# A program of its own for the first chunk of a state-space block with a mixture of experts on Trainium2

## The chip, the cores and the metric

One core of a Trainium2 chip runs the whole kernel. Its engines are TensorE (PE, with its weight loads as PEld), VectorE (DVE), ScalarE (ACT), GpSimd (POOL) and SyncE (SP), which here only issues DMAs. The metric is the device time of one execution in microseconds (us), lower is better; a kernel's time is the median of its runs.

## The reference

A pre-norm block on x of 4 x 1024 tokens with 128 features, all fp32. First half: 8 heads, each a small selective state-space model (16 features in, 32 inner channels, state 16); second half: 8 experts with the two best of each token. The core of it, shortened:

```python
x = x + ssm(layernorm(x)); x = x + moe(layernorm(x))

xz = einsum('blhd,hde->blhe', xh, W_in); xin, z = split(xz)
xc = silu(conv_b + sum_j conv_w[..., j] * shifted_j(xin))       # 4 taps
dtr, B, C = split(einsum('blhd,hde->blhe', xc, W_xp))           # 1, 16, 16
dt = softplus(einsum('blhr,hrd->blhd', dtr, W_dt) + b_dt)
h_t = exp(dt_t * A) * h_{t-1} + dt_t * B_t * x_t;  y_t = h_t . C_t
out = einsum('blhe,hed->blhd', (y + Dp * xc) * silu(z), W_out)
```

## The kernel before, in words

The 4096 tokens are cut into 8 chunks of 512 (TOK). Two successive chunks make up one sequence, so every second chunk starts from the carry of the one before it. A chunk passes three stages: A (layer norm, projections, convolution, dt, B and C), the scan with its output product, and C (output projection, second norm, routing, experts). The stages of different chunks are overlapped by software: `step(ca, cb, cc, cd, par)` runs stage A of chunk `ca`, the scan of `cb` and stage C of `cc` and `cd`. Each engine has a `step` of its own, a loop over DI = 32 slots (one per pair of inner channel and half), and tables such as `PE_AT`, `ACT_AT`, `SP_AT` say in which slot each piece of work is issued. Engines run their instructions strictly in this order and wait on counting semaphores. `steps` (L294) calls `step(0, None, None, None, 0)` first: stage A of chunk 0 alone, with nothing to overlap; then `step(1, 0, ...)`, called step 1 below, in which chunk 0 is scanned while chunk 1 passes stage A.

Stage A, with the lines of the profile: VectorE takes the statistics (L780), GpSimd the inverse deviation and shift (L430, L432), ScalarE normalizes into `xn` (L477), TensorE transposes (L614), ScalarE copies to `xnT` (L472, L553). TensorE's `project` (L604) then does the products: the convolution is folded into the input weights, so that xin of half T (NT = 2 halves of 128 channels) is a sum of four products, one per tap (`wtap`); then the two halves of z (`win`), the dt-rank product (`wdtr`, L633), dt of T=0 and T=1 (`wdt`), C and B (`wbc`). All nine fill the same PSUM bank, `ps_ab[par]`, one after another: each waits until ScalarE or VectorE has taken out the one before it (L483 conv with its bias, L565 Silu to `xc`, L567 and L568 Silu of z, L573 dt-rank with a row of ones, L491 to L497 and L794 softplus in two parts to `val`). An fp32 product shows as two matmul records in the trace. GpSimd multiplies dt by x (L425).

`val` (dt and dt*x of two halves T) goes to DRAM (`spread_out`, L343), and `fetch` (L356) reads it back with each channel's row broadcast to the 16 states: 256 KB per row, two rows (dt and dt*x) per slot, AHEAD = 8 slots ahead. For each slot ScalarE makes the decay exp(dt*A) (L467, `decays`), VectorE the drive dt*x*B (L744) and the scan (L763), GpSimd the product with C (L399), and TensorE adds the products up into `ps_y` (L598). SP's order in step 0, by `SP_AT`: dt T=0 at slot 17, dt*x T=0 at 21, dt T=1 at 24, then the fetches of slots 0 to 7 in slots 24 to 31, with dt*x T=1 at 31.

Ahead of `steps`, SP loads x, then six small arrays under one semaphore, then the experts' weights (L320 to L332). VectorE builds the block-diagonal mixer weights (L946 to L972) and signals them together (`s_wmix`); TensorE waits for that before its first instruction, ScalarE for all six loads before its first table load:

```python
            act.wait_ge(s_w1, 16 * SMALL)                                # L457
            act.preload_act_table_set("natural_log_exp_and_others")      # L458
...
            pe.wait_ge(s_w1, 16 * SMALL)                                 # L587
            pe.wait_ge(s_wmix, 1)
```

## Time and profile before

| | |
|---|---|
| runs | 674.78, 675.42, 676.16 us; median 675.42 |
| the profiled execution | 671.86 us, span 670.1 us |
| busy | PE 83%, DVE 79%, ACT 66%, POOL 66% of the span |
| DMA | 152.53 MB, mean 228 GB/s |
| first fetch of rows, first scan | 42.32 us, 50.67 us after the span's start |

The span goes from the first to the last instruction. Busy shares are means over the whole span, in which the opening is a stage like none that follows: there, one chunk alone passes from engine to engine. A row of a timeline gives the start and the length of an instruction (or of several alike, xN), and in brackets how long its engine had been idle and what released it.

### The profile page before, as it was taken

The numbers are of one execution on the slowest core, as the hardware profiler recorded it, in microseconds if no ns is written. First come the engines' busy times: TensorE is split into PE (matmuls) and PEld (weight loads), VectorE is DVE, ScalarE is ACT, GpSimd is POOL, SyncE is SP. The second block draws the span as 40 slices with busy tenths as digits, with TensorE's granted clock in tenths as the row PEclk, the third lists the DMA queues.
The fourth block names the chain that finished last, engine by engine and source line by source line (L and its number), as shares of the span: only waits on it lengthen the run. The fifth ranks groups of instructions, "written<-read, shape, count | busy, mean of one in ns | idle before, by whom it ended". The sixth has DMA issues, their size and how long they took to land.

```text
span 670.1 us, 8681 instructions
## 1 busy us (share of the span) xinstructions
PE 555.0 (83%) x2448; PEld 271.1 (40%) x2448; DVE 531.8 (79%) x883; ACT 441.8 (66%) x870; POOL 443.7 (66%) x404
## 2 busy tenths in 40 slices
PE   1655653299999899999998999899999986799696
PEld 1212110142554355425552555345544543355364
DVE  4018879989999898998998999989989988984300
ACT  2434744367777887788679867787878774475254
POOL 0016658555897789777877888678967895587133
PEclk9966857596999899969999999889998997799699
DMA  7059999998999999999999998999999999890000
GB/s 213 0 145 258 251 271 316 282 229 237 237 274 280 236 285 334 242 220 258 285 271 259 263 341 257 233 230 278 298 249 222 290 284 271 229 241 1 16 1 16
DMA packets 93750, 152.53 MB, mean 228 GB/s; under 512 B 9902, under 2 KB 23366, under 8 KB 93702
## 3 DMA queue, kind: packets, MB, share of 16 engines
q1 hardware_dynamic: 93702, 151.98, 85.9%
q8 instruction: 19, 0.31, 0.2%
q14 instruction: 29, 0.24, 0.1%
HBM read 141.46 MB, written 10.49 MB: 227 GB/s over the span
## 4 chain that ended last, share of the span: by engine, by line
PE 42%; DVE 9%; ACT 8%; issue 3%; POOL 1%; DMA 1%; POOLq 0%; DVEq 0%; ACTq 0%
PE ps_c L675 11%; PE ps_c L656 11%; PE ps_y L598 5%; PE ps_ab L604 5%; DVE state L763 4%; PE ps_dr L656 3%; DVE ps_dr L744 2%; PE ps_ab L675 2%; PE ps_c L670 2%; ACT scaled L513 2%; ACT xn L477 1%; DMA rows<-spread 1%; ACT rows L467 1%; POOL rstdc L430 1%; PE ps_c L688 1%
## 5 line engine op out<-in xcount | busy, mean ns | idle before, releaser
L399 POOL TENSOR_TENSOR prod<-state,cmat 128x512 f32<-128x512 f32 x256 | 322.8, 1274 | 97.3 <-DVE state L763 85.1
L467 ACT ACTIVATE rows<-rows,neg_a 128x512 f32<-128x512 f32 x256 | 175.7, 720 | 38.8 <-DMA rows<-spread 38.5
L744 DVE TENSOR_TENSOR ps_dr<-rows,ps_ab 128x512 f32<-128x512 f32 x256 | 173.5, 678 | 15.3 <-PE ps_ab L604 8.8
L763 DVE TENSOR_TENSOR_SCAN state<-rows,carry,ps_dr 128x512 f32<-128x512 f32 x128 | 162.7, 1272 | 4.4 <-ACT rows L467 4.1
L763 DVE TENSOR_TENSOR_SCAN state<-rows,ps_dr 128x512 f32<-128x512 f32 x128 | 155.0, 1211 | 5.1 <-ACT rows L467 4.9
L656 PE MATMUL ps_c<-xn2T,w 128*128 128x512 f32 x224 | 131.0, 669 | 4.4 <-ACT hid L503 4.4
L675 PEld LDWEIGHTS ps_c<-w,hid 128*128 128x128 f32 x896 | 111.8, 191 | 35.6 <-issue 35.6
L675 PE MATMUL ps_c<-w,hid 128*128 128x128 f32 x896 | 122.6, 281 | 0.0
L503 ACT ACTIVATE hid<-ps_c,b 128x512 f32<-128x512 f32 x112 | 77.3, 690 | 64.8 <-PE ps_c L656 64.1
L442 POOL TENSOR_TENSOR acc<-scaled,acc 128x512 f32<-128x512 f32 x56 | 71.2, 1272 | 19.0 <-ACT scaled L513 17.2
L598 PE MATMUL ps_y<-prod,cst 128*32 128x512 f32 x512 | 77.7, 683 | 6.1 <-POOL prod L399 6.1
L513 ACT ACTIVATE scaled<-ps_c,gates 128x128 f32<-128x128 f32 x224 | 63.8, 368 | 15.8 <-PE ps_c L675 15.8
L604 PE MATMUL ps_ab<-xnT,wtap 128*128 128x512 f32 x128 | 62.7, 634 | 3.1 <-ACT cv L483 1.6
L656 PEld LDWEIGHTS ps_c<-xn2T,w 128*128 128x128 f32 x224 | 37.1, 203 | 40.1 <-issue 22.4
L425 POOL TENSOR_TENSOR val<-val,xc 128x512 f32<-128x512 f32 x16 | 20.3, 1268 | 34.3 <-DVE val L794 34.3
L604 PE MATMUL ps_ab<-xc,wbc 128*128 128x512 f32 x64 | 35.4, 681 | 7.8 <-DVE val L794 7.1
L794 DVE SCALAR_TENSOR_TENSOR val<-ps_ab,soft 128x512 f32<-128x512 f32 x16 | 11.0, 687 | 38.4 <-ACT soft L497 38.4
L604 PEld LDWEIGHTS ps_ab<-xnT,wtap 128*128 128x128 f32 x128 | 24.6, 203 | 36.8 <-issue 27.1
L483 ACT ACTIVATE cv<-ps_ab,chn 128x512 f32<-128x512 f32 x16 | 11.0, 686 | 39.9 <-PE ps_ab L604 39.9
L614 PE MATMUL ps_ab<-cst,xn 128*128 128x128 f32 x32 | 6.3, 332 | 37.0 <-ACT xn L477 24.1
L604 PE MATMUL ps_ab<-xnT,wdt 64*128 64x512 f32 x32 | 24.6, 859 | 12.0 <-ACT xnT L573 6.8
L430 POOL TENSOR_TENSOR rstdc<-varc,minus_half 128x4 f32<-128x4 f32 x8 | 8.1, 1016 | 38.1 <-DVE neg_mc L787 38.1
(102 smaller groups left out, 498.1 us busy)
## 6 DMA issues: line engine op xcount, KB each, us to landing
rows<-spread SPq DMA_DIRECT2D x512, 256.0 KB, 6.6
spread<-val SPq DMA_DIRECT2D x32, 256.0 KB, 6.6
xt<-x_in SPq DMA_DIRECT2D x8, 256.0 KB, 4.7
xres<-x_in SPq DMA_DIRECT2D x8, 256.0 KB, 6.3
block_out<-acc SPq DMA_DIRECT2D x8, 256.0 KB, 2.3
w<-w_in SPq DMA_DIRECT2D x1, 1024.0 KB
cw_b<-conv_w_in SPq DMA_DIRECT2D x1, 512.0 KB, 3.8
cst<-consts_in SPq DMA_DIRECT2D x1, 158.0 KB, 2.6
```

What stands on the lines that cost most here:

```text
L399: pool.tensor_tensor(prod[:, n_mod(i), :], state[:, n_mod(i), :], cmat[:, par, :], ALU.mult).then_inc(s_pr, 1)
L425: pool.tensor_tensor(val[:, 1, T, :], val[:, 0, T, :], xc[:, par, T, :], ALU.mult).then_inc(s_dx, 1)
L442: pool.tensor_tensor(acc[:, :, :], scaled[e % 2][:, :, :], before[:, :, :], ALU.add).then_inc(s_ad, 1)
L467: act.activation(rows[:, 0, i % AHEAD, :], rows[:, 0, i % AHEAD, :], ACT.Exp, scale=neg_a[:, d:d + 1]).then_inc(s_de, 1)
L503: act.activation(hid[:, e % 2, half, :], hidden_bank(c, half)[:, :], ACT.Relu, bias=b1[:, 2 * e + half:2 * e + half + 1]).then_inc(s_re1, 1)
L513: op = act.activation(scaled[e % 2][:, t, :], out_bank(c, e)[:, t * P:(t + 1) * P], ACT.Copy, scale=gates[:, t, e:e + 1])
L598: mm = pe.matmul(ps_y[32 * s:32 * s + 32, :], ysel[:, q, :], prod[:, n_mod(NS * g + s), :], start=False, stop=(q == NQ - 1))
L604: mm = pe.matmul(bank[:, :], a, b, start=(j == 0), stop=(j == len(weights) - 1))
L656: pe.matmul(hidden_bank(c, half)[:, :], w1[:, e, half * P:(half + 1) * P], xn2T[:, :], start=True, stop=True).then_inc(s_l1, 1)
L675: mm = pe.matmul(bank[:, t * P:(t + 1) * P], hid[:, e % 2, half, t * P:(t + 1) * P], w2[:, e, half, :], start=False, stop=(t == TT - 1 and ...
L744: dve.tensor_tensor(ps_dr[i % DRB][:, :], rows[:, 1, i % AHEAD, :], ps_ab[par][:, :], ALU.mult).then_inc(s_dr, 1)
L763: dve.tensor_tensor_scan(state[:, n_mod(i), :], rows[:, 0, i % AHEAD, :], ps_dr[i % DRB][:, :], initial, ALU.mult, ALU.add).then_inc(s_h, 1)
```

## The change

Step 0 is replaced by a function `opening` on each engine, written out in order and without slots. The small loads are split into three that the projections need (constants, input weights, convolution weights; semaphore `s_w0`) and three that they don't, and the mixer weights are signalled in three parts. ScalarE loads the Silu table at once, without a wait, and normalizes. VectorE clears one tile, and TensorE multiplies it five times (`BEFORE`) into `ps_y`, before it waits for anything else. Each product of chunk 0 has a bank of its own, borrowed from later stages: `ps_dr` for the two tap sums and dt T=0, `ps_c` for dt T=1 and C, `ps_y` and `ps_ab[1]` for z, `ps_ab[0]` for transposes, rank and B. Silu reads the tap sums in PSUM with the bias of the convolution (no copy to `cv`); the dt-rank is taken out by VectorE; z is only copied, and its Silu is done in step 1, next to that of chunk 1. dt*x of chunk 0 is made by VectorE. SP writes dt and dt*x of T=0, fetches slots 0 to 7, and only then writes T=1. Chunk 1 gets a few waits for the borrowed banks and buffers.

```diff
+BEFORE = 5
...
             sp.dma_start(xt[:, :, :], x[0:TOK, :].rearrange("(t p) c -> p t c", p=P)).then_inc(s_x, 16)
-            sp.dma_start(cst[:, :], consts).then_inc(s_w1, 16)
+            sp.dma_start(cst[:, :], consts).then_inc(s_w0, 16)
+            sp.dma_start(win_c[:, :], w_in).then_inc(s_w0, 16)
+            sp.dma_start(cw_b[:, :, :], cw.rearrange("(k c) -> k c", k=TAPS).partition_broadcast(P)).then_inc(s_w0, 16)
             sp.dma_start(chn[:, :], chan).then_inc(s_w1, 16)
-            sp.dma_start(win_c[:, :], w_in).then_inc(s_w1, 16)
-            sp.dma_start(cw_b[:, :, :], cw.rearrange("(k c) -> k c", k=TAPS).partition_broadcast(P)).then_inc(s_w1, 16)
...
+            def opening():
+
+                sp.wait_ge(s_xn, TT)
+                load(xt, 1, s_x)
+                for w in range(2):
+                    spread_out(0, w, 0, 0)
+                for i in range(AHEAD):
+                    fetch(0, i, 0)
+                for w in range(2):
+                    spread_out(0, w, 1, 0)
...
-            act.wait_ge(s_w1, 16 * SMALL)
-            act.preload_act_table_set("natural_log_exp_and_others")
-            act.activation(pos_a[:, :], alog[:, :], ACT.Exp).then_inc(s_apos, 1)
...
+            def opening():
+
+                act.preload_act_table_set("silu_and_others")
+                act.wait_ge(s_rs, 2)
+                normalize(xt, rstd, shift, xn, s_xn)
+                act.wait_ge(s_ta, 1)
+                act.activation(xnT[:, 0, TAPS - 1:], ps_ab[0][:, :], ACT.Copy).then_inc(s_xnT, 1)
+                act.activation(xnT[:, 1, 0:TAPS - 1], ps_ab[0][:, TOK - TAPS + 1:], ACT.Copy)
+                act.wait_ge(s_w1, 16 * SMALL)
+                for T in range(NT):
+                    act.wait_ge(s_ta, 2 + T)
+                    act.activation(xc[:, 0, T, :], ps_dr[T][:, :], ACT.Silu,
+                                   bias=chn[:, C_CB + T:C_CB + T + 1]).then_inc(s_xc, 1)
+                act.preload_act_table_set("natural_log_exp_and_others")
+                act.activation(pos_a[:, :], alog[:, :], ACT.Exp).then_inc(s_apos, 1)
+                for T, (v, part) in enumerate(((ps_dr[2], soft[:, :]), (ps_c[0], cv[:, 1, :]))):
+                    act.wait_ge(s_ta, 6 + T)
+                    act.activation(part, v[:, :], ACT.Abs).then_inc(s_spa, 1)
...
+                act.wait_ge(s_ta, 8)
+                act.activation(cmat[:, 0, :], ps_c[1][:, :], ACT.Copy).then_inc(s_c, 1)
+                for T, bank in enumerate((ps_y, ps_ab[1])):
+                    act.wait_ge(s_ta, 5 + 4 * T)
+                    act.activation(sz[:, 0, T, :], bank[:, :], ACT.Copy).then_inc(s_z, 1)
+                for i in range(LOOK - 1):
+                    decays(0, i)
...
                         if i == ACT_AT["silu"]:
                             act.wait_ge(s_ta, 9 * ca + 5)
+                            if ca == 1:
+                                act.wait_ge(s_z, 2)
+                                for T in range(NT):
+                                    act.activation(sz[:, 0, T, :], sz[:, 0, T, :], ACT.Silu).then_inc(s_sz, 1)
...
-            pe.wait_ge(s_w1, 16 * SMALL)
-            pe.wait_ge(s_wmix, 1)
...
+            def opening():
+
+                pe.wait_ge(s_zero, 1)
+                for _ in range(BEFORE):
+                    pe.matmul(ps_y[:, :], prod[:, 0, 0:P], prod[:, 0, :], start=True, stop=True)
+                pe.wait_ge(s_w0, 16 * PROJ)
+                pe.wait_ge(s_xn, TT)
+                for t in range(TT):
+                    mm = pe.transpose(ps_ab[0][:, t * P:(t + 1) * P], xn[:, t, :], ident)
+                mm.then_inc(s_ta, 1)
+                shifted_in = [xnT[:, 0, k:k + TOK] for k in range(TAPS)]
+                xcs = [xc[:, 0, T, :] for T in range(NT)]
+                pe.wait_ge(s_wmix, 1)
+                pe.wait_ge(s_xnT, 1)
+                for T in range(NT):
+                    project([wtap2[:, k, T, :] for k in range(TAPS)], shifted_in, ps_dr[T])
+                pe.wait_ge(s_wmix, 2)
+                pe.wait_ge(s_xc, 2)
+                for T in range(NT):
+                    mm = pe.matmul(ps_ab[0][32 * T:32 * T + 32, :], wdtr[:, T, :], xcs[T], start=True, stop=True)
+                mm.then_inc(s_ta, 1)
+                project([win2[:, 2, :]], [xnT[:, 0, TAPS - 1:]], ps_y)
+                pe.wait_ge(s_dtr, 1)
+                project([wdt2[:, 0, :]], [cv[0:64, 0, :]], ps_dr[2])
+                project([wdt2[:, 1, :]], [cv[0:64, 0, :]], ps_c[0])
+                pe.wait_ge(s_wmix, 3)
+                project([wbc2[:, 0, T, :] for T in range(NT)], xcs, ps_ab[0], s_b)
+                project([wbc2[:, 1, T, :] for T in range(NT)], xcs, ps_c[1])
+                project([win2[:, 3, :]], [xnT[:, 0, TAPS - 1:]], ps_ab[1])
...
+            def opening():
+
+                dve.wait_ge(s_ta, 4)
+                dve.tensor_scalar(cv[0:64, 0, :], ps_ab[0][0:64, :], cst[0:64, K_ONE:K_ONE + 1], None, ALU.add
+                                  ).then_inc(s_dtr, 1)
+                for T, (v, part) in enumerate(((ps_dr[2], soft[:, :]), (ps_c[0], cv[:, 1, :]))):
+                    dve.wait_ge(s_spa, 3 * T + 3)
+                    dve.scalar_tensor_tensor(out=val[:, 0, T, :], in0=v[:, :], scalar=0.0, in1=part,
+                                             op0=ALU.max, op1=ALU.add).then_inc(s_dt, 1)
+                    dve.wait_ge(s_dt, T + 1)
+                    dve.tensor_tensor(val[:, 1, T, :], val[:, 0, T, :], xc[:, 0, T, :], ALU.mult).then_inc(s_dx, 1)
+                    if T == 0:
+                        dve.wait_ge(s_apos, 1)
+                        dve.tensor_scalar(neg_a[:, :], pos_a[:, :], -1.0, None, ALU.mult).then_inc(s_aneg, 1)
+                drives(0, 0, 0)
+
             dve.memset(minus_half[:, :], -0.5).then_inc(s_half, 1)
+            dve.memset(prod[:, 0, :], 0.0).then_inc(s_zero, 1)
             first_stats()
```

On VectorE the mixer weights follow in the order taps (`s_wmix` 1), dt-rank and dt (2), B, C, skip and output (3).

## Rows read from the trace of the kernel before

**Rows 1.** The chain that ended last: shares of the span by engine.
```profile
PE 42%; DVE 9%; ACT 8%; issue 3%; POOL 1%; DMA 1%; POOLq 0%; DVEq 0%; ACTq 0%
```

**Rows 2.** Timeline of 0 to 14 us: start us, length us, what.
```profile
2.24 0.43 SPq L323 DMA_DIRECT2D win_c<-w_in_in  x1
...
3.42 0.87 DVE L780 BATCH_NORM_STATS2 st<-xt 128x6 f32<-128x128 f32 x4 [2.55 <-DMA xt<-x_in]
...
6.23 0.20 POOL L432 TENSOR_TENSOR shift<-neg_m,rstd 128x4 f32<-128x4 f32 x1
7.53 1.28 ACT L458 ACT_TABLE_LOAD   x1 [7.53 <-DMA alog<-a_log_in]
...
7.68 0.62 DVE L946 TENSOR_TENSOR win<-win_c,cst 128x512 f32<-128x512 f32 x1
...
8.33 1.43 DVE L951 TENSOR_TENSOR wtap<-cw_b,win 128x256 f32<-128x256 f32 x4
...
8.96 1.63 ACT L477 ACTIVATE xn<-xt,shift,rstd 128x128 f32<-128x128 f32 x4
...
12.91 1.09 PE L614 MATMUL ps_ab<-cst,xn 128*128 128x128 f32 x4 [12.91 <-DVE wout L972]
```

**Rows 3.** Timeline of 14 to 31.5 us.
```profile
14.74 5.10 PE L604 MATMUL ps_ab<-xnT,wtap 128*128 128x512 f32 x8 [0.75 <-ACT xnT L472]
...
20.62 3.70 PE L604 MATMUL ps_ab<-xnT,wtap 128*128 128x512 f32 x8 [0.78 <-ACT cv L483]
...
29.74 0.57 ACT L568 ACTIVATE sz<-ps_ab 128x512 f32<-128x512 f32 x1
...
30.37 1.10 PE L633 MATMUL ps_ab<-xc,wdtr 128*32 128x512 f32 x4 [2.33 <-ACT sz L568]
```

**Rows 4.** Timeline of 32 to 52 us.
```profile
32.37 2.07 PE L604 MATMUL ps_ab<-xnT,wdt 64*128 64x512 f32 x2 [0.89 <-ACT xnT L573]
...
36.42 0.69 DVE L794 SCALAR_TENSOR_TENSOR val<-ps_ab,soft 128x512 f32<-128x512 f32 x1 [23.37 <-ACT soft L497]
...
37.20 1.26 POOL L425 TENSOR_TENSOR val<-val,xc 128x512 f32<-128x512 f32 x1 [30.76 <-DVE val L794]
...
41.98 3.41 PE L604 MATMUL ps_ab<-xc,wbc 128*128 128x512 f32 x4 [2.74 <-DVE val L794]
...
42.32 8.95 SPq L356 DMA_DIRECT2D rows<-spread  x14
...
50.67 1.22 DVE L763 TENSOR_TENSOR_SCAN state<-rows,ps_dr 128x512 f32<-128x512 f32 x1
```

**Rows 5.** Timeline of 332 to 372 us, PE: the same product in a later chunk.
```profile
363.46 1.12 PE L604 MATMUL ps_ab<-xnT,wdt 64*128 64x512 f32 x2 [0.94 <-ACT xnT L573]
```

**Rows 6.** DMA of 0 to 60 us: busy tenths in 40 slices; issues, KB, us to landing.
```profile
DMA  0789999985100000000000000440489999999999
...
spread<-val SPq DMA_DIRECT2D x4, 256.0 KB, 2.0
...
cw_b<-conv_w_in SPq DMA_DIRECT2D x1, 512.0 KB, 3.8
```

**Rows 7.** Window in the opening: busy us of each engine, granted clock, DMA share, GB/s.
```profile
44.00:45.40 1.40, 1.39 (x3) 0.18 (x1) 0.00 (x0) 0.00 (x0) 0.00 (x0) 0.68 1.02 301
```

**Rows 8.** Windows in step 1, same columns.
```profile
62.00:92.00 30.00, 19.77 (x59) 4.75 (x57) 24.12 (x27) 17.93 (x28) 17.89 (x18) 0.78 1.07 252
92.00:122.00 30.00, 11.68 (x34) 3.05 (x34) 27.63 (x38) 12.84 (x19) 18.55 (x18) 0.67 1.06 311
```

**Rows 9.** Timeline of step 1, DVE: a drive that waits for its row.
```profile
92.19 0.69 DVE L744 TENSOR_TENSOR ps_dr<-rows,ps_ab 128x512 f32<-128x512 f32 x1 [1.75 <-DMA rows<-spread]
```

**Rows 10.** The cores: span and mean granted clock.
```profile
core 0: 670.1 us, clock 0.898
```

**Rows 11.** The chain that ended last, in order of time: two pieces, one pair of steps apart.
```profile
287.04 1.28 ACT L565
...
426.92 1.28 ACT L565
```

More of the change, by code:

```diff
@@ L270, in build @@
         R_STEPS = 17
-        SMALL = 6
+        PROJ = 3
+        SMALL = 3
         FFN = 6
@@ L292, in build, with steps @@
         block = ctx.enter_context(nc.Block())
-        def steps(eng, step):
-            step(0, None, None, None, 0)
+        def steps(eng, opening, step):
+            opening()
             step(1, 0, None, None, 1)
@@ L385, in step @@
                     sp.wait_ge(s_out, 16 * n_chunks)
-            steps(sp, step)
+            steps(sp, opening, step)
         @block.gpsimd
@@ L452, in _ @@
             pool.wait_ge(s_half, 1)
-            steps(pool, step)
+            steps(pool, opening, step)
         @block.scalar
         def _(act):
-            act.wait_ge(s_w1, 16 * SMALL)
-            act.preload_act_table_set("natural_log_exp_and_others")
-            act.activation(pos_a[:, :], alog[:, :], ACT.Exp).then_inc(s_apos, 1)
             def decays(c, i):
@@ L482, in conv_out @@
                 act.wait_ge(s_ta, 9 * c + 1 + T + 1)
+                if c == 1 and T == 1:
+                    act.wait_ge(s_dt, 2)
                 act.activation(cv[:, T, :], ps_ab[par][:, :], ACT.Identity,
@@ L581, in step @@
                             a_copy(cmat[:, par, :], 8, ca, par, s_c)
-            steps(act, step)
+            steps(act, opening, step)
         @block.tensor
         def _(pe):
-            pe.wait_ge(s_w1, 16 * SMALL)
-            pe.wait_ge(s_wmix, 1)
             def y_group(c, g, par):
@@ L732, in _ @@
             wout2 = wout[:, :, :, :].rearrange("p t h i -> p t (h i)")
-            steps(pe, step)
+            steps(pe, opening, step)
         @block.vector
@@ L942, in _ @@
             dve.memset(minus_half[:, :], -0.5).then_inc(s_half, 1)
+            dve.memset(prod[:, 0, :], 0.0).then_inc(s_zero, 1)
             first_stats()
-            dve.wait_ge(s_w1, 16 * SMALL)
             dve.memset(ones[:, :], 1.0)
+            dve.memset(xnT[:, 0, 0:TAPS - 1], 0.0)
+            for T in range(NT):
+                dve.memset(wdtr[:, T, H:32], 0.0)
+            dve.wait_ge(s_w0, 16 * PROJ)
             dve.tensor_tensor(win[:, :, :], win_c[:, :].unsqueeze(2).to_broadcast([P, 4 * DT, H]),
@@ L947, in _ @@
                               head_of_in.unsqueeze(1).to_broadcast([P, 4 * DT, H]), ALU.mult).then_inc(s_half, 1)
-            dve.memset(xnT[:, 0, 0:TAPS - 1], 0.0)
             dve.wait_ge(s_half, 2)
             for k in range(TAPS):
-                dve.tensor_tensor(wtap[:, k, :], cw_b[:, k, :],
-                                  win[:, 0:2 * DT, :].rearrange("p m h -> p (m h)"), ALU.mult)
+                tap = dve.tensor_tensor(wtap[:, k, :], cw_b[:, k, :],
+                                        win[:, 0:2 * DT, :].rearrange("p m h -> p (m h)"), ALU.mult)
@@ new lines, in _ @@
+            tap.then_inc(s_wmix, 1)
+            dve.wait_ge(s_w1, 16 * SMALL)
+            for T in range(NT):
+                dve.tensor_scalar(wdtr[:, T, 0:H], head_of_ch, wxp[:, T, 0:1], None, ALU.mult)
+                dve.tensor_tensor(wdt[:, T, :, :],
+                                  wdt_b[:, 0, T * P:T * P + P].rearrange("p (d h) -> p d h", h=H),
+                                  cst[0:64, K_HM3:K_HM3 + H].unsqueeze(1).to_broadcast([64, DT, H]), ALU.mult
+                                  ).then_inc(s_wdt, 1)
+                dve.wait_ge(s_wdt, T + 1)
+                bias_row = dve.scalar_tensor_tensor(out=wdt[:, T, :, :].rearrange("p d h -> p (d h)"),
+                                                    in0=wdt_b[:, 1, T * P:T * P + P],
+                                                    scalar=cst[0:64, K_ONE:K_ONE + 1],
+                                                    in1=wdt[:, T, :, :].rearrange("p d h -> p (d h)"),
+                                                    op0=ALU.mult, op1=ALU.add)
@@ L976, in _ @@
             last.then_inc(s_wmix, 1)
-            dve.wait_ge(s_apos, 1)
-            dve.tensor_scalar(neg_a[:, :], pos_a[:, :], -1.0, None, ALU.mult).then_inc(s_aneg, 1)
-            dve.wait_ge(s_aneg, 1)
             dve.memset(pick[:, :, :], 0.0).then_inc(s_ad, 1)
-            steps(dve, step)
+            steps(dve, opening, step)
 def n_mod(i):
```

36 lines of the change are left out of this document (19 added, 17 removed).

## The prediction, made before the changed kernel was run

> **What bounds the kernel now.** I read the views in this order: the chain of waits over the span, the timeline of the first 51 us, and then the stretch behind it, to see whether time won at the start is handed on.
>
> The chain lies on TensorE for 42% of the span [rows 1], but that is the work of the later steps; the change does not touch it. What it touches is the opening, and the timeline shows it to be one serial thread in which every engine mostly waits. ScalarE does nothing until the last small load has landed, at 7.53, then loads a table, and only then normalizes, from 8.96, though the shift was there at 6.43; TensorE's transposes start at 12.91, behind the last mixer weight, which they don't need [rows 2]. The eight tap matmuls of T=0 (two records per fp32 product) take 5.10 us and those of T=1 3.70, with a ScalarE copy between them because both fill one PSUM bank; the dt-rank product only starts at 30.37, after four more steps of that kind and a table load [rows 3]. From there each product waits for the one before it to be evacuated, at half speed (2.07 us for a dt product against 1.12 later on [rows 4, 5]); the first val is written at 37.11, and the first fetch of rows leaves SP at 42.32, behind the spread of the second half T=1 [rows 4]. The first scan starts at 50.67. So the opening is 50.7 us, of which the first fetch is the hinge: rows can't come before it.
>
> **The change, part by part.** I follow the new thread to the first fetch, with durations from the rows.
>
> 1. *Start.* ScalarE's wait for all small loads goes, its first table load of 1.28 lies beside the load of x, and normalizing starts behind the shift, 6.45, and takes 1.63: xn at 8.1 [rows 2]. The tap weights wait for three loads instead of six. cw_b moves one place up in SP's queue, to the issue at 2.24 [rows 2], and lands 3.8 later [rows 6], at 6.05; win 0.62 and the taps 1.43 [rows 2] end at 8.1. They are needed at 9.6, so this is covered by 1.5 us; if the load came 2 us later it would cost 0.5.
>
> 2. *Zeros.* The memset is bounded by nothing below and by the 0.62 of a 512-element product above [rows 2]; VectorE stands idle for 2.55 us there, until x lands at 3.42 [rows 2], so either is free. TensorE then starts five zero products at about 1.4. The trace has no matmul on zeros, so I price them as tap products: 5 x 2 records. The 5.10 of the first tap group against the 3.70 of the next [rows 3] says that the clock rose some 2.8 us into it (1.4 lost, at half speed), 4.6 after the transposes began; the products from 41.98 [rows 4] reached the high level at about 44.9, as the window's 0.68 between 0.50 and 1.00 says [rows 7], 2.9 after. A product is 0.85 at the high level (3.70/4 with its fill [rows 3]) and 1.71 at the low. Rising at 4.3 to 6.0, the five end at 7.1 to 8.0, before xn; never rising, at 9.9. I take no cost, and 1.8 as the upper bound.
>
> 3. *Products up to xc.* Transposes 1.09 at the low level [rows 2], so some 0.6 at the high, copy to xnT about 0.65 with its hand-overs: taps from 9.6. With a bank each, both groups run back to back: 3.70 and 3.4 (eight more records at the same pace), to 16.75, and T=0's Silu lies beside T=1's taps. Silu straight from PSUM is 0.57 [rows 3], and a 512-column instruction elsewhere up to 0.69; I take 0.7. The dt-rank product starts at 17.5, where it started at 30.37. The conv copies, both z products, their Silus and one table load are off this thread.
>
> 4. *dt.* Rank product 1.10 [rows 3]; its evacuation on VectorE 0.69 (also out of PSUM, as val is [rows 4]) with z's product in another bank beside it, and 0.2 for two hand-overs; dt0's product 1.12 at the high level [rows 5] instead of 2.07; softplus on ScalarE 1.98, from that product's end at 34.44 to val's start at 36.42 [rows 4]; val 0.69 [rows 4]. 17.5 + 1.1 + 0.9 + 1.1 + 2.0 + 0.7 gives val at 23.3, where it was 37.1. The second table load, 1.28, and the Exp of 32 columns, under 0.6, lie beside the rank and dt products: from 17.5 to 19.4 at most, needed at 20.6. With 1.2 us to spare they cost nothing; a load of twice the length would cost 0.1.
>
> 5. *dt\*x and SP.* dt*x on VectorE is a 512-element fp32 product, 0.62 to 0.69 instead of GpSimd's 1.26 [rows 4]; val and product of T=0 take 1.4 us together, and ScalarE needs 2.0 for T=1's softplus meanwhile, so T=1 isn't held up. The spread lands 2.0 after its issue [rows 6], so the first fetch leaves at 23.3 + 2.0 = 25.3 instead of 42.32: **17.0 us earlier**, 13.8 of it from the products and 3.2 because T=0's rows no longer queue behind T=1's dt. C, B and z1 run to about 25 on TensorE, before the first rows can be there (before, the first scan came 8.35 us after the first fetch [rows 4]).
>
> 6. *What is given back.* SP now issues T=1's two spreads behind all 16 fetches. Before, one of them went out ahead of the rows, in the time in which the first rows were still under way; now both lie in the stream. In the stretch from 62 to 92 the DMA engines are full at 252 GB/s [rows 8], so 256 KB more in front of the ninth pair of rows is 1.04 us. In that stretch the drives wait for rows, by 1.75 us at 92.19 [rows 9], so it is paid: 16.0 is left. (Row 16 needs those spreads; by the same rate they land at about 46, and the ninth scan lets its fetch go at some 52, at 2 us a scan.) Two Silus of z, 2 x 0.57 [rows 3], move into step 1 between its table loads, and the decays queue behind them; the 1.75 us of waiting for rows hides them. Uncovered they would cost 1.15. The new waits on banks in chunk 1 I cost at nothing: what they wait for is done by 27, before step 1 begins.
>
> At the stream a page speaks another way. The Trainium skill (DMA: Bandwidth & Descriptors, Bandwidth, "Where 436 GB/s comes from") puts the limit of HBM traffic at about 358 GB/s per core; an estimate by it is 0.73 us for 256 KB, and by it rows would no longer bound that stretch. By 252 GB/s the sum is 16.0, by the page's figure 17.0. The trace disagrees with it in that stretch, and the first rival tells where it comes nearer.
>
> **The sum.** The profiled execution took 671.86 us (its span is 670.1). Minus 16.0 that is 655.9. It lies 0.5% under the median of the three runs shown, 675.42, so I take the 16.0 off the median: **659.4 us**. Bounds: 17.0 kept whole and another 1 from a quicker Silu and evacuation give 657.4; zeros at 1.8 and Silus at 1.15 uncovered give 662.4.
>
> **Rivals.**
>
> *Rows don't bound step 1.* In the second half of that step the same engines, as full, carry 311 GB/s [rows 8]: a pair of 512 KB in 1.69 us, and VectorE is busy for 27.63 of the 30 us, so rows are hardly its limit there. If T=0's rows come at that rate too, T=1's spread hides and all 17.0 is kept: 658.4. Against it: chunk 0's first rows are the same transfers from the same places as before.
>
> *The zeros do not keep the clock up* (either zero operands don't raise it, or it falls again before the taps). Place: the taps from 9.6. For it: no row shows such products, and TensorE is idle most of the time between the last zeros and the first tap. Against it: the clock stayed high over the single waits of 0.8 us between the products of the opening [rows 3]. If it only falls, the first group costs 5.10 instead of 3.70, gain 14.6; if it never rose, the zeros end at 9.9 and the transposes at 11.0, the taps at 20.3 instead of 16.75: gain 12.5. Time 661 to 663.
>
> *Step 1 takes back more*: Silus, the second spread (1.04 more) and a late chunk-1 dt on SP's queue all uncovered: 16.0 - 1.15 - 1.04 - 1.5, time 663. For it: each moved piece lies in front of something in a strict queue. Against: the 1.75 us that VectorE waits there anyway.
>
> *Nothing lands*: something in step 1 is dated from launch and not from the first fetch. Against it: the DMA engines are empty from the twelfth to the twenty-fifth slice of 1.5 us, 16.5 to 37 [rows 6], so nothing of the launch reaches past it. 675.
>
> *Slower: the later steps fall to a lower clock.* Place: TensorE's part of the chain, 42% of 670.1 = 281 us, at a mean granted clock of 0.898 [rows 1, 10]. All steps now begin 16 us earlier against whatever the clock follows. If its mean fell to x there, they grow by 281 x (0.898/x - 1); from x = 0.85 that eats the whole gain (15.9), and at 0.84 the time is 679. Against it: the same table load of the same step of two successive pairs comes at 287.04 and 426.92 [rows 11], 139.88 apart; the pace belongs to the work, not to the date.
>
> **How the numbers follow.** Forecast 0.66, rows that don't bound 0.08, clock 0.14, more given back 0.08, nothing 0.015, slower 0.025. About 0.2% (1.35 us) is what a measurement of this kernel can tell from no change; the first four cases all lie far below it, so faster 0.96, same 0.015, slower 0.025. The range goes from 656.0 (the lower bound, less 1.4 for the spread of the median, as the three runs spread by 1.38) to 665.0 (the rivals of 663 with the same spread and a little for the two together).
>
> **What would show it.** Right: xn ending near 8.1, no ScalarE piece between the two tap groups, dt-rank at 17 to 18, first spread near 23.3, first fetch near 25.3, first scan near 33.7 (25.3 + 8.35), and the end 16 earlier. Tap groups of over 5 us show the clock rival; a wait for rows in step 1 that is shorter than before while decays are late shows the Silus. A first scan at 34 with an end earlier by under 10 us would prove wrong that the opening is handed on; a first fetch after 30 would break the sum itself.

## The result, and the profile after

The changed kernel takes 655.69 us (median of 4 runs, 650.05 to 657.62), the kernel before, beside it, 675.79 (4 runs, 674.78 to 676.79): ratio 0.9689, 95% interval 0.9623 to 0.9755. That is faster, as forecast, by 20.1 us where 16.0 were predicted, and 0.3 under the range's low end of 656.0. Beside each later experiment the kernel before ran again; its fast runs (a few were in a slower state) have a median of 672.1 each time.

The timeline of the changed kernel's opening answers [rows 2 to 4] (start us, length us, what):

```profile
0.73 1.28 ACT L554 ACT_TABLE_LOAD   x1 [0.73 <-PEq L1137]
...
1.48 6.80 PE L704 MATMUL ps_y<-prod 128*128 128x512 f32 x10 [1.48 <-DVE prod L1041]
...
6.59 1.65 ACT L492 ACTIVATE xn<-xt,shift,rstd 128x128 f32<-128x128 f32 x4 [4.58 <-POOL shift L451]
...
7.63 1.43 DVE L1052 TENSOR_TENSOR wtap<-cw_b,win 128x256 f32<-128x256 f32 x4
...
8.38 0.63 PE L708 MATMUL ps_ab<-cst,xn 128*128 128x128 f32 x4
...
9.79 7.11 PE L654 MATMUL ps_dr<-xnT,wtap 128*128 128x512 f32 x16 [0.78 <-ACT xnT L558]
...
17.77 1.05 PE L719 MATMUL ps_ab<-xc,wdtr 128*32 128x512 f32 x4 [0.87 <-ACT xc L563]
...
19.80 1.12 PE L654 MATMUL ps_dr<-cv,wdt 64*128 64x512 f32 x2
...
22.92 0.69 DVE L1031 SCALAR_TENSOR_TENSOR val<-ps_dr,soft 128x512 f32<-128x512 f32 x1 [3.31 <-ACT soft L573]
...
23.64 0.69 DVE L1034 TENSOR_TENSOR val<-val,xc 128x512 f32<-128x512 f32 x1
...
25.70 10.22 SPq L360 DMA_DIRECT2D rows<-spread  x16
...
34.31 1.22 DVE L845 TENSOR_TENSOR_SCAN state<-rows,ps_dr 128x512 f32<-128x512 f32 x1
```

The new thread is there almost to the date: xn ends at 8.24 (predicted 8.1), the taps start at 9.79 (9.6) and run as one block, the dt-rank product starts at 17.77 (17.5), val ends at 23.61 (23.3), the first fetch leaves at 25.70 (25.3), the first scan starts at 34.31 (33.7). The zeros' ten records take 6.80 us: at the low level they would take ten times 0.85, so the clock rose under them.

The cores, and step 1 in windows (us; busy of PE, PEld, DVE, ACT, POOL; granted clock; DMA share; GB/s), answer [rows 10] and [rows 8]:

```profile
core 0: 648.2 us, clock 0.923
```

```profile
45.00:75.00 30.00, 19.97 (x55) 5.22 (x58) 23.64 (x28) 19.02 (x29) 16.08 (x16) 0.73 1.07 257
75.00:105.00 30.00, 13.99 (x42) 3.12 (x34) 27.54 (x39) 12.47 (x19) 20.45 (x19) 0.67 1.07 290
```

The first stretch is full at 257 GB/s, as it was at 252, and the 358 of the Trainium skill (DMA: Bandwidth & Descriptors, Bandwidth, "Where 436 GB/s comes from") is reached in neither stretch: the trace still disagrees with it as a price for these rows.

The lead of the changed kernel over the one before, from the starts of the same scans in the two profiled runs, is 16.6 us at the first fetch, 16.36 at the first scan, 15.52 at the first scan of chunk 1 (123.10 to 107.58), then 17.1, 17.0, 19.2, 20.1, 22.0 and 22.0 at those of chunks 2 to 7, and 21.9 at the end (670.1 to 648.2). So in these two profiles the opening gave the predicted 16, and some 6 us came **in later steps, whose program the change does not touch**. Windows over one of the stretches in which the lead grows, between the first scans of chunks 3 and 4, show how; first the kernel before, then the changed one on the same work, 17 us earlier:

```profile
286.00:290.00 4.00, 3.77 (x22) 1.64 (x20) 2.83 (x4) 3.97 (x7) 3.30 (x3) 1.00 1.08 251
290.00:294.00 4.00, 2.69 (x5) 0.64 (x6) 3.93 (x11) 3.34 (x5) 2.54 (x2) 0.58 1.04 238
294.00:298.00 4.00, 4.00 (x8) 0.70 (x10) 3.79 (x12) 2.95 (x7) 2.28 (x2) 0.50 1.11 253
298.00:302.00 4.00, 4.00 (x17) 1.28 (x10) 3.88 (x6) 2.60 (x5) 2.78 (x4) 0.64 0.52 130
```

```profile
269.00:273.00 4.00, 3.80 (x22) 1.64 (x20) 2.83 (x4) 3.97 (x7) 3.33 (x3) 1.00 1.07 246
273.00:277.00 4.00, 2.17 (x6) 0.44 (x6) 3.93 (x11) 3.97 (x7) 2.55 (x2) 1.00 0.92 248
277.00:281.00 4.00, 3.18 (x12) 0.75 (x12) 3.79 (x12) 4.00 (x9) 2.26 (x2) 1.00 1.08 254
281.00:285.00 4.00, 3.56 (x20) 2.63 (x21) 3.97 (x7) 2.64 (x6) 2.79 (x3) 1.00 0.55 141
```

In the first lines the engines' busy times are alike to a few hundredths. Then comes a stretch in which TensorE has little to do (five or six records in 4 us); before, the granted clock is at 0.58 in that line and at 0.50 and 0.64 in the two behind it, where the work is dense again; after, it stays at 1.00. The dt-rank product in it shows the price, first before, then after:

```profile
290.54 1.85 PE L633 MATMUL ps_ab<-xc,wdtr 128*32 128x512 f32 x4 [0.76 <-ACT sz L568]
```

```profile
273.56 1.05 PE L685 MATMUL ps_ab<-xc,wdtr 128*32 128x512 f32 x4 [0.77 <-ACT sz L619]
```

What was open, then: whether the later steps' 6 us belong to the change, and whether the opening is worth 16.

### The profile page after: what moved, and what is told of

Same layout as the page of the kernel before. It is cut to its first block and busy times, and to the rows that moved or that the text cites. A ratio compares the mean times of both kernels' runs of the same rounds, so it can differ in the third digit from the quotient of the medians.

```text
span 648.2 us, 8703 instructions
## 1 busy us (share of the span) xinstructions
PE 543.4 (84%) x2458; PEld 270.6 (42%) x2458; DVE 533.9 (82%) x887; ACT 439.4 (68%) x867; POOL 441.6 (68%) x402
## 5 line engine op out<-in xcount | busy, mean ns | idle before, releaser
L738 PE MATMUL ps_c<-xn2T,w 128*128 128x512 f32 x224 | 124.8, 640 | 8.4 <-ACT hid L520 8.4
L648 PE MATMUL ps_y<-prod,cst 128*32 128x512 f32 x512 | 75.0, 661 | 5.6 <-POOL prod L414 5.6
L654 PE MATMUL ps_ab<-xnT,wtap 128*128 128x512 f32 x112 | 54.8, 634 | 1.5 <-ACT cv L500 0.8
L738 PEld LDWEIGHTS ps_c<-xn2T,w 128*128 128x128 f32 x224 | 35.6, 195 | 39.1 <-ACT hid L520 23.0
L654 PEld LDWEIGHTS ps_ab<-xnT,wtap 128*128 128x128 f32 x112 | 21.5, 203 | 30.9 <-issue 24.0
L752 PE MATMUL ps_c<-b_split,sel_e 24*128 24x512 bf16 x56 | 21.5, 384 | 13.5 <-ACT scaled L530 10.5
L654 PE MATMUL ps_ab<-xc,wbc 128*128 128x512 f32 x60 | 30.9, 640 | 1.8 <-DVE val L876 1.8
L500 ACT ACTIVATE cv<-ps_ab,chn 128x512 f32<-128x512 f32 x14 | 9.6, 686 | 31.3 <-PE ps_ab L654 31.3
L648 PEld LDWEIGHTS ps_y<-prod,cst 128*32 128x32 f32 x512 | 10.4, 112 | 48.8 <-issue 25.6
L752 PEld LDWEIGHTS ps_c<-b_split,sel_e 24*128 24x128 bf16 x56 | 5.1, 90 | 54.9 <-ACT scaled L530 31.3
```

The source lines that it names most:

```text
L648: mm = pe.matmul(ps_y[32 * s:32 * s + 32, :], ysel[:, q, :], prod[:, n_mod(NS * g + s), :], start=False, stop=(q == NQ - 1))
L654: mm = pe.matmul(bank[:, :], a, b, start=(j == 0), stop=(j == len(weights) - 1))
L738: pe.matmul(hidden_bank(c, half)[:, :], w1[:, e, half * P:(half + 1) * P], xn2T[:, :], start=True, stop=True).then_inc(s_l1, 1)
L752: pe.matmul(bank[:, :].rearrange("p (t d) -> p t d", t=TT), sel_e[:, e, :], b2_split[:, :].unsqueeze(1).to_broadcast([3 * E, TT, P]), star ...
```

## The experiments

Two theories. **Clock**: the opening is worth about 16; whatever more is gained or lost comes from the clock, which in the light stretches of later steps falls or stays, and does so differently from one run of the same program to the next. **Schedule**: the new order itself gains over 20. The extra products below write sums that nothing reads (they go into banks that the next product starts afresh), and no experiment leaves work of the reference out.

### The changed kernel again, unchanged

No edit.

> The changed kernel again, unchanged. Theory P (clock): the opening is worth 16 us, and the rest of the 20 us is the TensorE clock falling or staying up in a light stretch of the later steps, which differs from run to run. Then the five runs spread over some 7 us (650 to 658) and each run's span goes with its mean clock, about 3 us for 0.01. Theory Q (schedule): the earlier start itself shortens later steps; then runs agree within 2 us and span does not go with the clock.

Measured: 651.69 us (6 runs, 648.31 to 656.13), ratio 0.9727 (0.9673 to 0.978). Its profiled run took 656.13, span 654.3, clock 0.906: the same program as the profile above, 6.1 us longer. Up to chunk 2's first scan the two differ by 1.5 (179.64 against 178.17); behind it by 2.1, 3.4, 4.3 and 6.3 at chunks 3 to 6. So 6 us of that size come and go without any change of the program. Spans go with the mean clock only in part. In the first comparison's four runs they are 648.2 at 0.923, 652.2 at 0.905, 655.5 at 0.898 and 655.8 at 0.896; but the six runs here include 648.5 at 0.905, 649.3 and 653.4 at 0.902, and 654.3 at 0.906. A straight line through the twelve runs of the changed kernel (two come further below) does fall by the expected 3 us for 0.01, but single runs lie up to 3 us off it: the clock is not all that moves the span.

### A product more in each light stretch, in both kernels

One dense product before the first hidden product of each step (in a second kernel, two), in the changed kernel:

```
                 if (e, half) == (0, 0):
                     pe.wait_ge(s_x2T, c + 1)
+                    for _ in range(1):
+                        pe.matmul(ps_c[0][:, :], ident, xn2T[:, :], start=True, stop=True)
```

> The changed kernel with one extra dense product on TensorE (into a bank that the next product overwrites) in the light stretch of every step, between routing and the first expert product. Theory P: if one is enough to hold the clock, all runs lie together near 648 to 651 with a mean clock of 0.92 or more; if not, as the changed kernel plus up to 0.9 us per step, 656 to 663. Theory Q: no gain, 656 to 663.

> The same with two extra products. Theory P: the clock holds more surely, spread under 3 us, mean clock 0.92 or more, time 649 to 656 (each product is 0.85 us in eight steps, partly in an idle gap of 0.76). Theory Q: 662 to 670.

and the same edit, with one product, in the kernel before:

> The kernel before with the one extra product per step. Theory P: if the clock is held, it gains what the changed kernel gains by the same filler and more, since its runs lie with the clock down: 664 to 668, and it stands 15 to 17 us above the changed kernel with filler, which is the opening alone. Theory Q: 675 to 682, still 20 above.

Measured: 650.36 (648.64 to 652.01) with one, 653.18 (648.65 to 654.54) with two, 668.84 (12 runs, 663.95 to 673.11) in the kernel before, ratio 0.9965 (0.9931 to 1.0). One product is worth 1.3 us to the changed kernel (651.69 to 650.36, inside its spread) and 3.3 to the one before (672.12 to 668.84; 2.4 by the ratio, whose interval ends at nothing); a second adds nothing, and its runs spread by 5.9, where under 3 was expected. With one product each, the two kernels stand 18.5 apart: more than the 15 to 17 that the clock theory named, less than the 20 of the other. In the profiles of that pair the later steps run almost alike. The lead, from scan starts:

| us | first scan | chunk 1 | 2 | 3 | 4 | 5 | 6 | 7 | span |
|---|---|---|---|---|---|---|---|---|---|
| before, one product | 53.62 | 124.60 | 195.62 | 264.50 | 333.56 | 401.53 | 470.96 | 539.11 | 664.8 |
| after, one product | 33.76 | 106.94 | 177.81 | 246.62 | 315.39 | 383.64 | 452.89 | 520.39 | 646.8 |
| lead | 19.9 | 17.7 | 17.8 | 17.9 | 18.2 | 17.9 | 18.1 | 18.7 | 18.0 |

In this pair the lead stands still from chunk 1 on: the later steps hand the opening's gain on whole and add nothing. That speaks for the clock and against the schedule there. How much the opening gives, one pair does not tell. Here it is 17.7, with 2.2 us of a larger lead given back inside chunk 0. But the kernel with two products has the same program up to chunk 1's first scan, and its profile has that scan at 103.40: against it the lead there would be 21.2.

### Without the zeros

This and the next three start from the changed kernel with one product.

```
-BEFORE = 5
+BEFORE = 0
```

> The changed kernel with the one-product filler, without the five zero products. If the zeros hold the clock for the taps: the first tap group takes 5.1 to 5.9 us instead of 3.7, the first fetch leaves 1.4 to 2.5 us later (27.2 to 28.3 instead of 25.8), and the time is that much longer, 652 to 653 against 650.4. If TensorE's clock is up by then in any case, the first fetch stays at 25.8 or comes earlier.

Measured: 655.11 (4 runs, 652.9 to 660.22), 4.8 above the 650.36 with zeros. Timeline:

```profile
10.31 9.04 PE L654 MATMUL ps_dr<-xnT,wtap 128*128 128x512 f32 x16 [0.78 <-ACT xnT L558]
...
28.15 8.93 SPq L360 DMA_DIRECT2D rows<-spread  x14
```

The transposes take 1.09 instead of 0.63, the taps 9.04 instead of 7.11, and the fetch leaves 2.4 later (25.76 with zeros). So zeros do raise the clock, and it lives through the wait in front of the taps: the clock rival had a real mechanism, and the change is built so that it doesn't come to it. The medians differ by more than 2.4, but the four runs spread by 7.3, and the interval of the ratio (0.968 to 0.9838) overlaps the one with zeros (0.9655 to 0.9744): the later fetch is shown, its price in the total is not.

### Both of T=1's spreads ahead of the fetches

```
-                for w in range(2):
-                    spread_out(0, w, 0, 0)
+                for T in range(NT):
+                    for w in range(2):
+                        spread_out(0, w, T, 0)
                 for i in range(AHEAD):
                     fetch(0, i, 0)
-                for w in range(2):
-                    spread_out(0, w, 1, 0)
```

> The same kernel as a_fill1, with SP writing dt and dt*x of T=1 ahead of the 16 fetches, as the two of them that matter lay before. By my sum (the spread in the stream costs 1.04, behind the rows or ahead of them): first fetch 1.0 to 1.5 later, first scan 1 to 2 later, but the stretch of step 1 that waits for rows gets it back, so the scan of chunk 1 starts within 0.5 and the time within 1 of a_fill1. Rival: what counts is the first fetch, and the time is 1 to 2 longer.

Measured: 650.23 (648.72 to 652.08), no difference. The first fetch leaves at 26.78 instead of 25.76 and the first scan starts 1.3 later (35.06 for 33.76). Ahead of the eighth scan the kernel with one product waits 1.50 us for the ninth pair of rows, the pair in front of which the sum put the spreads; 0.4 of the 1.3 is left there (49.20 for 48.79), and from there the scans follow at 2.06 and 2.04 us, the pace of the rows. So in this pair the stream bounds that stretch, as the sum said, and an earlier first fetch is not worth its whole advance.

That chunk 1's first scan then comes at 106.96, against 106.94, is luck to that precision. With the same program up to there it comes at 103.40 with two products, and at 103.67 in the last experiment below; there the rows come at another rate. One window of step 1, first with one product, then in the last experiment (columns as above):

```profile
50.00:58.00 8.00, 7.31 (x28) 2.04 (x26) 7.13 (x8) 3.99 (x6) 4.98 (x5) 1.00 1.06 258
```

```profile
50.00:58.00 8.00, 7.31 (x28) 2.04 (x26) 7.64 (x10) 4.41 (x7) 3.63 (x5) 1.00 1.06 316
```

The DMA engines are full in both. At 316 GB/s the scans of slots 8 to 11 follow at 1.71 us, and no drive waits for a row. Over slots 8 to 13 three profiles of the changed kernel's variants have a pace of 1.80 to 1.87 us, and from chunk 0's first scan to chunk 1's they take 69.3 to 69.9; the nine others, with 2.04 to 2.16, take 71.6 to 76.9. So the rival by which rows don't bound fails in this pair and comes true in other runs. What sets the rate is not shown.

### dt*x of chunk 0 on GpSimd; one bank for both tap sums

```
-                    dve.wait_ge(s_dt, T + 1)
-                    dve.tensor_tensor(val[:, 1, T, :], val[:, 0, T, :], xc[:, 0, T, :], ALU.mult).then_inc(s_dx, 1)
...
+                for T in range(NT):
+                    pool.wait_ge(s_dt, T + 1)
+                    pool.tensor_tensor(val[:, 1, T, :], val[:, 0, T, :], xc[:, 0, T, :], ALU.mult).then_inc(s_dx, 1)
```

> The same kernel as a_fill1 with dt*x of chunk 0 on GpSimd (1.26 us) instead of VectorE (0.69). By my sum: the spread of dt*x T=0 0.6 later, the first fetch unchanged at 25.8 (it waits for dt alone), its second row 0.6 later, first scan 0.3 to 0.6 later, time within 0.6.

```
                 for T in range(NT):
-                    project([wtap2[:, k, T, :] for k in range(TAPS)], shifted_in, ps_dr[T])
+                    if T == 1:
+                        pe.wait_ge(s_xc, 1)
+                    project([wtap2[:, k, T, :] for k in range(TAPS)], shifted_in, ps_dr[0])
...
-                    act.activation(xc[:, 0, T, :], ps_dr[T][:, :], ACT.Silu,
+                    act.activation(xc[:, 0, T, :], ps_dr[0][:, :], ACT.Silu,
```

> The same kernel as a_fill1 with both tap sums in one PSUM bank, so that the second waits for the first Silu. By my sum: 0.8 us between the groups and the pipe's fill, first fetch 0.9 to 1.0 later (26.7), time 0.5 to 1.0 longer. If the bank is what the opening gained by, several us.

Measured: dt*x on GpSimd 650.34 (649.08 to 653.8), no difference in time. Its fetch leaves at 26.20, 0.44 late, but its taps already start 0.46 late (10.31 for 9.85), as the zeros ended at 9.09 there. Its first scan follows the fetch by 8.89, where the profiles with dt*x on VectorE have 8.00 to 8.81: a gain of that move is not shown. One bank: 654.15 (645.96 to 655.82), ratio 0.9694 (0.959 to 0.9797); its fetch leaves at 27.28, 1.5 late, of which 0.4 stand before the taps, which wait for their weights there; the two tap groups are 3.70 each with 0.84 between them. What the bank is worth in the total stays unclear at that spread.

### More Silus in step 1

The sum hid two moved Silus in step 1. Four more of them at the same place, on a table that is loaded there anyway, in the changed kernel with one product:

```
                                     act.activation(sz[:, 0, T, :], sz[:, 0, T, :], ACT.Silu).then_inc(s_sz, 1)
+                                for k in range(4):
+                                    act.activation(scratch[:, k, :], cst[:, 0:1].to_broadcast([P, TOK]), ACT.Silu)
```

> The same kernel as a_fill1 with four more Silus of 512 columns behind the two of z that the change moved into step 1 (2.3 to 2.5 us more on ScalarE between its table loads). My sum had the two moved ones hidden by 1.75 us of waiting for rows. If that is so, the four cost part of their time only: the scan of chunk 1 0.5 to 1.5 later. If nothing hides them, 2.4 later; if ScalarE has more room there than I saw, under 0.3.

Measured: 652.48 (651.36 to 654.02), 2.1 above 650.36, but the ratios, 0.9711 and 0.9699 with intervals of about 0.01, do not tell the two apart. The four lengthen ScalarE's block, the Silus between its two table loads, by 2.1 us. VectorE's timeline at the block's end, first without, then with the four:

```profile
65.92 1.22 DVE L847 TENSOR_TENSOR_SCAN state<-rows,ps_dr 128x512 f32<-128x512 f32 x1 [2.79 <-ACT rows L482]
```

```profile
70.02 1.22 DVE L850 TENSOR_TENSOR_SCAN state<-rows,ps_dr 128x512 f32<-128x512 f32 x1 [4.56 <-ACT rows L483]
```

This is the scan of slot 14. It waits 2.79 us for ScalarE's decay already without the four; in the kernel before, at 81.17, it waited 1.07. With them it follows slot 13's by 6.81 instead of 4.91, so 1.9 of the 2.1 are lost there. Behind the block ScalarE's decay of slot 20 waits for its row, first without, then with the four:

```profile
73.92 0.72 ACT L482 ACTIVATE rows<-rows,neg_a 128x512 f32<-128x512 f32 x1 [2.40 <-DMA rows<-spread]
```

```profile
76.86 0.72 ACT L483 ACTIVATE rows<-rows,neg_a 128x512 f32<-128x512 f32 x1 [1.24 <-DMA rows<-spread]
```

ScalarE's softplus for chunk 1 queues behind that decay, and slot 19's scan behind what VectorE makes of it. So with the four that scan follows slot 18's by 2.97 instead of 3.96, and 1.0 comes back. As far as one profile of each tells, that leaves 0.9 of the four, within the 0.5 to 1.5 expected if the wait for rows covers a part. Chunk 1's first scan itself comes 4.4 later (111.35 for 106.94), more than the Silus last; 2.2 of it stand at slot 13 already, ahead of the block, as the rows came more slowly in that run (2.16 us a scan for 2.04).

The two Silus that the change moved can be read in the same way, in four profiles each of the kernel before and the changed one (the other looks follow below). From slot 13's scan to slot 14's the mean grows from 3.62 to 4.83, by 1.2, which is their 1.15; from slot 18's to slot 19's, where the wait of [rows 9] stands between them, it falls from 5.72 to 3.89, by 1.8. So the two are paid where they stand, and the wait for rows behind them gives the time back, with the sign that the prediction named: a shorter wait for rows while decays are late. The two alone were not put back.

### The kernel before with its clock held in the opening

On the kernel before with one product: two, three and three extra products in the idle gaps ahead of the dt-rank, second dt and C products, the first of them:

```
                 if i == PE_AT["dtr"]:
+                    if isinstance(c, int) and c == 0:
+                        for _ in range(2):
+                            pe.matmul(ps_ab[1][:, :], ident, xnT[:, 0, TAPS - 1:], start=True, stop=True)
```

> The kernel before with the one-product filler per step and, in its opening, two or three extra dense products in each gap in which TensorE waits (ahead of the dt-rank, dt T=1 and C products), into a bank that is free then. If the clock is a part of what the opening gained: dt0, dt1 and C at the high level, first fetch 1.9 earlier than in the same run's serial chain would give (40.4 to 42.7), time 665 to 667 against 668.8 of b_fill1, and the rest, 15 to 16.5 above a_fill1, is the order and the banks. If the clock in the opening does not matter: 668 to 670.

Measured: 666.87 (657.81 to 669.62), 2.0 under 668.84; the ratios, 0.9885 (0.9819 to 0.9952) and 0.9965 (0.9931 to 1.0), lie further apart, but their intervals overlap. Timeline:

```profile
7.86 1.28 ACT L458 ACT_TABLE_LOAD   x1 [7.86 <-DMA alog<-a_log_in]
...
33.77 1.12 PE L604 MATMUL ps_ab<-xnT,wdt 64*128 64x512 f32 x2 [0.94 <-ACT xnT L573]
...
41.82 8.93 SPq L356 DMA_DIRECT2D rows<-spread  x14
```

The dt product is at 1.12, where [rows 4] and the kernel it is made from have 2.07. The fetch leaves 33.96 us after ScalarE's first table load, against 35.54 in that kernel (44.57 less 9.03). So some 1.6 us of the change's gain is the opening's clock, and the rest the new order and its banks: 16.5 (666.87 − 650.36) by the medians, with the reservation that the spreads are wide and that the extra products can themselves delay what stands behind them.

### Three looks more at the kernel before, two more at the changed one

No edits.

> The kernel before, profiled once more. Theory P2: its opening is not 50.7 us in every run, as its weights land 1.5 us earlier or later and its products run at whichever clock level is up: first fetch anywhere from 42.3 to 44.6, first scan 50.7 to 53.6, and dips of the clock in later steps in other places. Theory P1: the opening is fixed at 42.3 and 50.7 within 0.3, and only later steps differ.

> The kernel before, a third profile. If my profile's opening was the short end of a spread: first fetch 43 to 45.5, first scan 51.5 to 54. If the second one was the exception: 42.3 and 50.7 within 0.3.

> The kernel before, a fourth profile, with the same two possibilities as b_look2: first fetch 43 to 45.5 if the opening has a spread, 42.3 within 0.3 if not.

> The changed kernel, a third profile. First fetch 25.6 to 26.3 and first scan 33.7 to 34.6 as in all its kind so far; the scan of chunk 1 at 107 to 109; what comes behind it goes with the clock.

> The changed kernel, a fourth profile, expected as a_look2: first fetch 25.6 to 26.3, first scan 33.7 to 34.6, the scan of chunk 1 at 107 to 109.

Measured, in us, with the profiles already shown:

| | first fetch | first scan | chunk 1 | chunk 2 | chunk 7 | time |
|---|---|---|---|---|---|---|
| before | 42.32 | 50.67 | 123.10 | 195.29 | 543.23 | 671.86 |
| before, again | 45.30 | 53.75 | 128.48 | 199.21 | 546.23 | 675.91 |
| before, third | 43.70 | 51.95 | 124.30 | 195.00 | 542.08 | 670.52 |
| before, fourth | 43.76 | 52.19 | 127.04 | 197.69 | 544.93 | 672.45 |
| after | 25.70 | 34.31 | 107.58 | 178.17 | 521.22 | 650.05 |
| after, again | 26.18 | 34.33 | 109.09 | 179.64 | 527.47 | 656.13 |
| after, third | 26.11 | 34.67 | 109.13 | 179.92 | 526.37 | 655.03 |
| after, fourth | 25.98 | 34.79 | 106.42 | 178.32 | 522.49 | 651.23 |
| means apart | 17.8 | 17.6 | 17.7 | 17.8 | 19.7 | 19.6 |

The profile on which the prediction rested had the shortest opening of the kernel before of the four. The rows say why they differ: ScalarE's first table load, which waits for the last small load, started there at 7.53, and in the others at 8.17, 8.33 and 8.09; the first tap group took 5.10 there, and 6.73, 5.67 and 5.97 in the others, as the clock rose later in it; and the dt-rank product of the repeated run came at the low clock. Its fetch, at 45.30, lies past the 44.6 expected at most. The timeline of that run:

```profile
8.17 1.28 ACT L458 ACT_TABLE_LOAD   x1 [8.17 <-DMA alog<-a_log_in]
...
32.65 1.92 PE L633 MATMUL ps_ab<-xc,wdtr 128*32 128x512 f32 x4 [2.34 <-ACT sz L568]
...
45.30 8.29 SPq L356 DMA_DIRECT2D rows<-spread  x13
```

The changed kernel's fetch, whose xn does not wait for that load, lies within 0.5 us in its four. Further on it spreads too: the two last looks have the first scan at 34.67 and 34.79, just past the 34.6 expected, and chunk 1's at 109.13 and 106.42, on both sides of the expected 107 to 109. In the means of four the lead is 17.6 at chunk 0's first scan, 17.3 at slot 13, 16.1 behind ScalarE's block, 18.0 at slot 19 and 17.7 at chunk 1.

### A product more where TensorE waits at the end

If light stretches cost clock, those that are left are worth filling: in the last two chunks TensorE waits for the second norm with little beside it. On the changed kernel with one product:

```
                 if i == PE_AT["turn2"]:
+                    if is_last(c, 2):
+                        for _ in range(5 if is_last(c, 1) else 4):
+                            pe.matmul(ps_ab[0][:, :], ident, xnT[:, 0, TAPS - 1:], start=True, stop=True)
```

> The same kernel as a_fill1 with four and five extra dense products while TensorE waits for the second norm of the last two chunks, where the clock falls in every profile so far (0.50 over some 8 us each). If the dips are what they look like, the router and first expert products run at the high level there and the time falls by 3 to 5 us, to 645 to 648. If the waits around them set the time, no change, 650 to 651.

Measured: **643.83 us** (640.51 to 647.52), ratio 0.9584 (0.9535 to 0.9633), 6.5 under the kernel it was made from; it beats both. TensorE's timeline at the last turn, first without, then with the products:

```profile
601.97 1.11 PE L778 MATMUL ps_c<-cst,xn 128*128 128x128 f32 x4 [5.43 <-ACT xn L492]
...
604.32 1.88 PE L787 MATMUL ps_c<-wr,xn2T 128*128 128x8 f32 x8
...
607.90 5.81 PE L740 MATMUL ps_dr<-xn2T,w 128*128 128x512 f32 x10
```

```profile
593.45 4.46 PE L778 MATMUL ps_ab<-xnT,cst 128*128 128x512 f32 x10
...
599.05 0.66 PE L781 MATMUL ps_c<-cst,xn 128*128 128x128 f32 x4 [1.14 <-ACT xn L492]
...
600.72 1.06 PE L790 MATMUL ps_c<-wr,xn2T 128*128 128x8 f32 x8
...
602.58 4.83 PE L740 MATMUL ps_dr<-xn2T,w 128*128 128x512 f32 x10
```

An idle wait of 5.43 us becomes 4.46 us of products and 1.14 of wait; the turn falls from 1.11 to 0.66, the router's products from 1.88 to 1.06, the first hidden ones from 5.81 to 4.83. The spans' difference is 6.3 (646.8 to 640.5), the clocks are 0.927 and 0.944. At chunk 7's first scan the two profiles stand at 520.39 and 520.56, so all of it arises behind that scan, where the nine products lie (from 536.80 and from 593.45). That is more than the 3 to 5 expected.

## Why the prediction missed, by its own steps

Sign and mechanism held: the opening was shortened by order and banks, the gain was handed on, and no rival took it away. The time lies 3.7 below the 659.4. Of the gain, 17.7 stand at chunk 1 in the means of four, where 16.0 were predicted, and 1.9 come behind it, where nothing was; the rest of the 20.1 is which runs were compared. The steps:

1. **Start, zeros, products, dt, SP.** Dates as predicted, within 0.7 us at every point of the first profile. Two covers were thinner than said. The tap weights, given 1.5 us of cover, end at 9.07 there, 0.7 ahead of the taps; in the repeated run they end at 10.19, and the taps wait for them and start at 10.24, 0.45 later. And the zeros end at 8.28, not by 8.0: without cost there, but in the two last looks at 8.98 and 8.85, with xn done by 8.10 and 8.24, so that the transposes start only at 8.82 and 8.69.

2. **17.0 earlier at the fetch.** Mis-sized, on the side of the kernel before: its opening was taken from one profile (42.32), the shortest of four whose mean is 43.77. Against the mean the fetch comes 17.8 earlier, 0.8 more than the sum, although the new fetch itself is 0.7 later than predicted (25.99 for 25.3). The change removes not only waits but the opening's dependence on when the last small load lands and on the clock; one profile can't show that.

3. **What is given back: 1.04.** Mis-sized: in the means of four nothing is, as the lead is 17.6 at the first scan and 17.7 at chunk 1's. The late spreads do cost where they lie (0.4 between slots 4 and 8), and the two Silus 1.2 at ScalarE's block; but the wait for rows behind the block, which the sum let hide the Silus alone, gives back 1.8. In single pairs the sum comes out between 2.2 given back and 1.6 gained, as the rows' rate changes from run to run: 252 GB/s was one run's figure. With 17.8 for 17.0 and 0.1 for 1.04 the opening's sum reads 17.7 instead of 16.0, with profiles that differ by 2.7 and 5.4 at chunk 1.

4. **The later steps.** Costed at nothing, and allowed only as a loss ("the pace belongs to the work, not to the date", from two table loads of one profile). Wrong as a step: the same program took 648.31 to 657.62 us in its runs, with the clock falling in some light stretches and not in others. Its rival had the right place, and the sign ran the other way: 6 us of gain between the two profiles first compared, 1.9 between the means of four (19.6 − 17.7). That one extra product per step gives 3.3 to the kernel before and 1.3 to the changed one fits that size, though neither is clear of the spread. Whether this 1.9 belongs to the change, by how its steps meet the clock, or to the chance of which runs were looked at, the clock's and the rows' rate, **stays open**: four profiles of each, with spreads of 5.4 and 6.1, don't settle it.

5. **The range.** Its low end allowed 1.4 for the spread of the median. Three runs of the kernel before spread by 1.38; 17 later ones go from 664.46 up. The range mistook three close runs for the kernel's spread.

## What to carry to other kernels

Profile the opening of a kernel several times before pricing a change to it: loads at the start land at different times, the clock rises at different points, transfers run at different rates, and a change that removes such a dependence gains their mean, not what one profile shows. Where the granted clock dips in light stretches, put its price into the range on both sides. And where TensorE idles on a wait ahead of dense work, a few products on data at hand, with a free bank, can pay: here 6.5 us for nine.

## What was not expected of the hardware

- The same program's clock falls in other places from run to run, and the span follows in part: 648.2 us at 0.923, 655.8 at 0.896, but at 0.902 to 0.906 anything from 648.5 to 654.3. Where it rises differs too: the zeros' ten records, always started at 1.48 or 1.49, took 6.04 to 7.61 us. The Trainium skill (TensorE: Matmul & The Clock Gate, "Part 1: The HAM clock gate") says that the point of the rise differs between runs of one kernel. The trace agrees.
- Products on zeros raise the clock: without them the taps took 9.04, with them 7.11.
- The same row transfers, with the DMA engines full, moved 258 GB/s in one run and 316 in another over the same 8 us of step 1, with the same program up to there.
- The landing of the last small load, issued in the same order each time, moved from 7.53 to 9.03 us over six profiles, four of the kernel before and two of its variants (by the start of the table load that waits for it).
